# Indexed gathers and scatters of a routed feed-forward pass: padding slots given indices past a stated bound

**Profiler page.** One profiled execution on the slowest core, in us unless ns is written; L12 is line 12 of the kernel. 1 busy time (PEld: TensorE's weight loads), 2 busy tenths in 40 slices (PEclk: granted clock), 3 DMA queues, 4 the chain that ended last, 5 costly groups with the idle time before them and its releaser, 6 DMA issues.

```text
span 1618.4 us, 28043 instructions
## 1 busy us (share of the span) xinstructions
PE 1401.1 (87%) x9168; PEld 1091.7 (67%) x9168; DVE 1061.1 (66%) x1981; ACT 785.9 (49%) x2501; POOL 688.3 (43%) x991
## 2 busy tenths in 40 slices
PE   7988937779989899899899999998888889898884
PEld 4666623557777777777777777777777768675662
DVE  5633456668968888789888788798675420473335
ACT  1022216656756757767667667677564331102220
POOL 0266530354453552544644535634534500016662
PEclk9899969799999999999999999999998979889997
DMA  9222230020120211201211201201122331612334
GB/s 350 62 84 92 79 147 15 7 56 16 42 69 16 55 45 36 58 29 45 65 30 31 81 29 30 69 29 42 28 62 82 102 114 53 260 53 87 92 86 161
DMA packets 130957, 116.99 MB, mean 72 GB/s; under 512 B 58944, under 2 KB 115328, under 8 KB 130048
## 3 DMA queue, kind: packets, MB, share of 16 engines
q1 hardware_dynamic: 121216, 90.20, 17.6%
q0 software_dynamic: 9024, 24.65, 5.1%
q10 hardware_dynamic: 576, 0.34, 0.1%
HBM read 80.30 MB, written 34.87 MB: 71 GB/s over the span
## 4 chain that ended last, share of the span: by engine, by line
PE 66%; DVE 13%; ACT 6%; issue 6%; DMA 5%; POOL 3%; another core or an unknown queue 1%; SPq 0%; DVEq 0%; POOLq 0%; ACTq 0%
PE proj L1241 9%; PE low L1367 6%; PE tree L1367 5%; PE chain L556 5%; DVE big L2811 4%; PE gates L534 4%; PE low L534 3%; PE proj L1287 2%; PE chain L1453 2%; PE tree L1411 2%; PE tree L1436 2%; PE proj L1499 2%; PE proj L1281 2%; DVE x L903 2%; PE proj L523 2%
## 5 line engine op out<-in xcount | busy, mean ns | idle before, releaser
L3531 POOL TENSOR_TENSOR big<-big 128x512 f32<-128x512 f32 (+6 forms) x112 | 62.0, 553 | 386.2 <-PE low L1367 137.1
L2811 DVE SCALAR_TENSOR_TENSOR big<-proj,pall,big 128x1022 f32<-128x1022 f32 x129 | 164.5, 1275 | 13.9 <-ACT big L2093 7.8
L1241 PE MATMUL proj<-xT,wqkv 128*128 128x512 f32 x344 | 158.6, 604 | 6.7 <-DVE big L2811 6.0
L980 POOL DMA_INDIRECT inv<-xn_scr,gidx x94 | 91.1, 969 | 167.6 <-DVE sidx L841 107.0
L2967 DVE TENSOR_TENSOR KQ<-KQ,big 128x1024 f32<-128x1024 f32 x112 | 149.2, 1332 | 19.2 <-PE low L1367 11.8
L3533 POOL TENSOR_TENSOR big<-big 128x512 f32<-128x512 f32 x112 | 144.3, 1288 | 0.0
L1367 PE MATMUL low<-KQ,big 128*128 128x128 f32 x896 | 128.2, 288 | 12.6 <-ACT big L2252 5.5
L1367 PE MATMUL tree<-KQ,big 128*128 128x128 f32 x896 | 127.5, 287 | 10.6 <-issue 8.0
L1367 PEld LDWEIGHTS low<-KQ,big 128*128 128x128 f32 x896 | 114.3, 198 | 19.0 <-issue 14.7
L1367 PEld LDWEIGHTS tree<-KQ,big 128*128 128x128 f32 x896 | 115.5, 200 | 16.8 <-issue 13.8
L626 ACT COPY big<-proj 128x256 f32<-128x256 f32 x94 | 35.2, 374 | 166.8 <-PE proj L523 126.0
(11 more groups left out here) (307 smaller groups left out, 3562.3 us busy)
## 6 DMA issues: line engine op xcount, KB each, us to landing
big<-in_w_ex SPq DMA_DIRECT2D x2, 4864.0 KB, 20.3
big<-in_w_ex SPq DMA_DIRECT2D x2, 4256.0 KB, 18.9
big<-y_scr SPq DMA_DIRECT2D x8, 1024.0 KB, 8.0
m_img<-big SPq DMA_DIRECT2D x16, 512.0 KB, 3.2
inv<-t_img SPq DMA_DIRECT2D x16, 512.0 KB, 4.1
big<-t_img SPq DMA_DIRECT2D x16, 512.0 KB, 5.1
o_scr<-obuf SPq DMA_DIRECT2D x15, 512.0 KB, 4.1
wqkv<-in_wqkv SPq DMA_DIRECT2D x16, 384.0 KB, 3.6
```

The source lines that it names most:

```text
L980: ge.indirect_dma_start(out=xg[:, j % GOT, :], out_offset=None, in_=xn_scr[f], in_offset=bass.IndirectOffsetOnAxis(ap=gidx[:, j:j + 1], ax ...
L1241: m = te.matmul(place(h, j)[:, b, :], wqkv[:, h % 2, j, k, :], xT[:, k, b * T:(b + 1) * T], start=(k == 0), stop=(k == KB - 1))
L2811: ve.scalar_tensor_tensor(conv[:, :, d:T], place(h, j)[:, :, 0:T - d], pall[:, h, 4 * j + 3 - d:4 * j + 4 - d], conv[:, :, d:T], ALU.mult, ...
```

**Timings so far.**

| what | value |
| --- | --- |
| median of three runs | 1615.8 us |
| the profiled execution's own time | 1620.23 us |
| its span in the trace | 1618.4 us |
| PE busy | 1401.1 us (87%) |
| DVE busy | 1061.1 us (66%) |
| ACT busy | 785.9 us (49%) |
| POOL busy | 688.3 us (43%) |
| L980, gathers, POOL | 94 instructions, 91.1 us, mean 969 ns |
| L986, scatters, POOL | 94 instructions, 92.6 us, mean 985 ns |
| queue q0, software_dynamic | 9024 packets, 24.65 MB |

**Reference program.**

```python
def ffn(x, gate_w, w_gate, w_up, w_down, sw_gate, sw_up, sw_down):
    scores = softmax(x @ gate_w.T)                  # [1024, 16]
    topk_w, topk_idx = top_k(scores, 4)
    topk_w = topk_w / sum(topk_w)
    combine = zeros(T, E).at[arange(T)[:, None], topk_idx].add(topk_w)
    a = silu(einsum('th,ehi->tei', x, w_gate)) * einsum('th,ehi->tei', x, w_up)
    y = einsum('tei,eih->th', a * combine[:, :, None], w_down)
    return y + silu(x @ sw_gate) * (x @ sw_up) @ sw_down

x = x + 0.5 * ffn(layernorm(x), ...)
x = x + attention(layernorm(x), ...)
x = x + 0.5 * ffn(layernorm(x), ...)
```

**Change tried.** The indices of padding slots become values past a bound. For the gather the index is the token number, or, for a padding slot, at least 4099; for the scatter it is the pair number, or at least 4096. Both transfers state the last valid index and take indices beyond it as no error, so that such a slot moves nothing. `y_scr` loses its rows behind the 4096. Since a skipped row leaves its slot in `xg` as it was, the 8 tiles of `xg` are set to zero once before each pass (a memset of 128 x 2048 on GpSimd), and counts of a semaphore shift by one.

```diff
-        y_scr = [nc.dram_tensor(f"y_scr{f}", (TOPK * TOK + BLOCKS * P, H), F32, kind="Internal").ap() for f in range(2)]
+        y_scr = [nc.dram_tensor(f"y_scr{f}", (TOPK * TOK, H), F32, kind="Internal").ap() for f in range(2)]
...
                 ve.wait_ge(router, done + 33)
-                ve.tensor_scalar(gidx[:, 0:BLOCKS], which[:, 3, 0:BLOCKS], -1.0, 0.0, ALU.add, ALU.max).then_inc(rk_idx.sem, 1)
-                ve.tensor_scalar(which[:, 0, 0:BLOCKS], which[:, 3, 0:BLOCKS], -1.0, 0.0, ALU.add, ALU.max).then_inc(router, 1)
                 ve.scalar_tensor_tensor(which[:, 4, 0:BLOCKS], got, 0.0, spare, ALU.is_equal, ALU.mult).then_inc(router, 1)
-                ve.wait_ge(router, done + 35)
-                ve.scalar_tensor_tensor(which[:, 1, 0:BLOCKS], which[:, 0, 0:BLOCKS], float(TOPK), which[:, 2, 0:BLOCKS],
-                                        ALU.mult, ALU.add).then_inc(router, 1)
+                ve.wait_ge(router, done + 34)
+                ve.scalar_tensor_tensor(gidx[:, 0:BLOCKS], which[:, 3, 0:BLOCKS], -1.0, which[:, 4, 0:BLOCKS], ALU.add, ALU.add)\
+                    .then_inc(rk_idx.sem, 1)
+                ve.tensor_scalar(which[:, 0, 0:BLOCKS], which[:, 3, 0:BLOCKS], -1.0, float(TOPK), ALU.add, ALU.mult).then_inc(router, 1)
+                ve.tensor_tensor(which[:, 1, 0:BLOCKS], which[:, 2, 0:BLOCKS], which[:, 4, 0:BLOCKS], ALU.add).then_inc(router, 1)
                 ve.wait_ge(router, done + 36)
-                ve.tensor_tensor(sidx[:, 0:BLOCKS], which[:, 1, 0:BLOCKS], which[:, 4, 0:BLOCKS], ALU.add).then_inc(rk_idx.sem, 1)
+                ve.tensor_tensor(sidx[:, 0:BLOCKS], which[:, 0, 0:BLOCKS], which[:, 1, 0:BLOCKS], ALU.add).then_inc(rk_idx.sem, 1)
...
                 ge.indirect_dma_start(out=xg[:, j % GOT, :], out_offset=None, in_=xn_scr[f],
-                                      in_offset=bass.IndirectOffsetOnAxis(ap=gidx[:, j:j + 1], axis=0))\
+                                      in_offset=bass.IndirectOffsetOnAxis(ap=gidx[:, j:j + 1], axis=0), bounds_check=TOK - 1,
+                                      oob_is_err=False)\
                     .then_inc(s_g[j % GOT], 16)
...
                 ge.indirect_dma_start(out=y_scr[f], out_offset=bass.IndirectOffsetOnAxis(ap=sidx[:, j:j + 1], axis=0),
-                                      in_=ob[:, j % PUT, :], in_offset=None).then_inc(s_sc[j % PUT], 16)
-
+                                      in_=ob[:, j % PUT, :], in_offset=None, bounds_check=TOPK * TOK - 1, oob_is_err=False).then_inc(s_sc[j % PUT], 16)
+
+            if f:
+                ge.wait_ge(x_up, 8)
+            ge.memset(xg, 0.0).then_inc(att_zero, 1)
+            ge.wait_ge(att_zero, 2 if f == 0 else 5)
             ge.wait_ge(s_xn, 64 * (f + 1))
             ge.wait_ge(*rk_idx.of(f, 1))
...
-    out[:, 160:160 + BLOCKS] = TOPK * TOK + np.arange(BLOCKS) * P + p
+    out[:, 160:160 + BLOCKS] = TOPK * (TOK + 1) + np.arange(BLOCKS) * P + p
```

More of the change, by code:

```diff
@@ L375, in sync @@
             rows_in(sy, 0)
-            sy.wait_ge(att_zero, 3)
+            sy.wait_ge(att_zero, 4)
             sy.dma_start(t_img.rearrange("s q x -> (s q x)").rearrange("(p x) -> p x", p=P), inv[:, 0:BN * IMAGE * 16 // P])\
@@ L1306, in g_sT @@
                 if h == 0:
-                    te.wait_ge(att_zero, 3)
+                    te.wait_ge(att_zero, 4)
                 te.transpose(G[0:4 * BN, 0:P], s_in[:, :, :].rearrange("p c j -> p (c j)"), ident[:, :]).then_inc(sT.sem, 1)
@@ L2800, in attention_ve @@
         def attention_ve(ve):
-            ve.wait_ge(att_zero, 3)
+            ve.wait_ge(att_zero, 4)
             ve.wait_ge(zeroed, 2)
```

**Forecast.** The prediction took TensorE to set the pace inside both feed-forward passes, GpSimd close behind. From 1615.8 us it took 2.6 (1.6 landing, 1 burst stall), giving 1613.2, rounded up to 1613.5 us, range 1606 to 1622.

**Outcome.** New time over old: 1.0087, so slower.

The change made the kernel slower: 1630.08 us against 1615.18 us (medians of ten runs each), a ratio of 1.0087 with a 95% interval of 1.0061 to 1.0113, which is 10 to 18 us.

The account below looks back on a forecast made before the run.

Parts of the forecast that it names:

- the cost of the bounded form: GpSimd's indexed transfers: instruction time taken as unchanged; sum of 1613.2 us rounded up to 1613.5 for some cost of the bound.
- Second step: Mid-pass in both feed-forward passes: TensorE sets the pace, 2.49 us a block; GpSimd, 2.56 us a pair, has little to spare.
- case for a slower kernel: Gather and scatter pairs: bounded form costs GpSimd 0.4 us more each, about 15 us a pass, 1645 us; slower given 0.18.
- the lead of eight tiles: GpSimd's gathers run ahead by a ring of eight tiles, taken off some 35 pairs in the slower estimate.
- The last scatter's landing: End of each pass, before the reading back: 2.41 us, estimated 0.8 us less as the last block is all padding; -1.6 us.
- The long stop in the burst of twelve gathers: About 17 us into each pass's burst, every engine stalls behind gather traffic; 0.5 us less in each pass, -1 us.
- A third less data: Each transfer list skips 1920 of 6016 slots; mid-pass, TensorE does not wait for this data; small-transfer overlap left at zero.
- the order of the index operations: Index lists: the first comes one short VectorE operation later, the second one earlier, within 0.2 us; counted as nothing.
- the zeroing alone: Zeroing of the gather tiles: hidden in the 53.48 us for which GpSimd waits for the indices.

**Why the prediction was wrong.**

**Cause.** The loss of 0.87% (interval 0.61 to 1.13%, about 14 us) comes from stating a last valid index at all; skipping isn't needed for it. With only the bounded form, every index valid and nothing skipped, the kernel was 0.78% slower (0.46 to 1.11%). With the two bounds held in registers, so that no MOVE stands between a wait and its transfer, it was 0.21% slower (0.01 to 0.42%).

**The step that failed: the cost of the bounded form.** The prediction took the instruction time as unchanged and rounded its sum up by 0.3 us for the bound, without a reason for that size; the bounded form alone cost 0.78%, 11 us between the medians. Two things grew on GpSimd. A gather takes 1.03 us instead of 0.97 and a scatter 1.02 instead of 0.99. And the semaphore wait now sits on the MOVE: from the end of VectorE's copy to the start of the scatter that waits for it passed 0.29 us before, 0.78 us after, and 0.27 us with the bounds in registers. This second one is the larger. Without the MOVE, but with the longer instructions, a block in the stretch where gathers and scatters alternate took 2.99 us as before; with it 3.03 to 3.06 us, and 3.08 to 3.09 us with the whole change. An estimate: about ten such waits in each pass at 0.49 us make 10 us. The kernel with the bounds written into each transfer and the one with the bounds in registers lie 9 us apart by their ratios (3 to 15 us), but their passes only 1.4 us in one trace of each. The Trainium skill, page Perfetto Trace Analysis, section "DMA Instruction — SWDGE (GPSIMD)", says that such an instruction is decoded and pushed into a wait queue, where it waits for its semaphores. The trace agrees so far as a transfer that carries its own wait starts 0.27 to 0.30 us after the release; that a MOVE ahead of it keeps this preparation from being done during the wait is argued, not shown.

**Second step: TensorE was said to set the pace in the middle of a pass, with 2.49 us a block, and GpSimd to have a little to spare.** That is so only in the last blocks, where scatters stand alone. Where gathers and scatters alternate, GpSimd issues without a gap for three or four pairs, then all engines stop, so that a block took 2.99 us before and 3.07 us after. With 17 gathers fewer in each pass the stops all but went, a block took 2.5 us, and the kernel took 1584.95 us against 1611.25. With gathers that move no row the stops stayed (1624.7 us). So GpSimd's work was on the path there, through the stops. The waits of 1.55 us in GpSimd's timeline before were the sign of it. The prediction's case for a slower kernel was drawn up on the right engine, but with 0.4 us more for each transfer and 15 us a pass (its own terms give between about 10 and 24 us, by how the lead of eight tiles is counted); measured were 0.03 to 0.06 us on each and 0.49 us at each wait, 4 to 5 us a pass in the trace.

**What stays open.** The passes of the two traces differ by 9.3 us, against a timed loss of about 14 us; with the bounded form alone it is 3.9 us in the passes against a timed 11 us. The attention part, whose code is the same, took 1231.9 to 1243.1 us, longer in the traces in which TensorE was longer at 1.2 GHz. The four traces with a stated bound have 1238.5 to 1243.1 us there, and those without 1231.9, 1232.9, 1235.2 and 1240.8 us. So a part of the timed loss may come through the clock in code that the change doesn't touch; no run separates this.

**The gains.** The last scatter's landing was to get 0.8 us shorter: it went from 2.41 to 2.10 us, 0.3 us, and is 2.43 us with the bounded form alone. The reading back behind it grew from 4.86 to 5.30 us, and from the last scatter's start to the end of the kernel it was 22.90 us for 22.73: no gain. The long stop in the burst of twelve gathers was to end 0.5 us earlier in each pass: in both, ScalarE woke 16.57 us after the first gather instead of 17.2 us. The size is right, but perhaps by luck, since it isn't shown to be an effect of skipping: with the bounded form alone, nothing skipped, ScalarE woke after 14.3 us. VectorE's first copy of a block's result came 12.8 us after the first gather there, against 17.1 before and 14.4 with the change. The pass got no shorter in any of them.

**What was right.** A third less data (24.65 to 16.82 MB) on queues that were not the limit brought no gain that shows; the order of the index operations moved the first gather by 0.08 us; the zeroing alone changed the time by nothing that can be measured (ratio 1.0019, interval 0.9991 to 1.0048).

**What to carry to other kernels.**

In this kernel the cost of an indexed transfer was GpSimd's issue, not the bytes: skipping slots saves only what waits for the data, so look first whether anything does. Before an option of an instruction is added, look for what else it puts into the queue: an instruction that takes over the wait lengthened every real wait here by 0.49 us, and a constant put into a register once avoided it. Where an engine is busy back to back with such transfers and everything stops at intervals, try taking work from that engine: 34 gathers fewer, on an engine that was busy for 43% of the time, were worth 26 us.

**What the runs showed of the hardware.**

- An indexed transfer of 128 rows of 1 KB held GpSimd for 0.97 us (gather) or 0.99 us (scatter) with 0.30 us between two of them, and for 1.03 and 1.02 us with a bound. A gather of which every index was past the bound took 1.03 us as well. The Trainium skill, page DMA: Bandwidth & Descriptors, section "SWDGE vs HWDGE vs iDMA", says that on this path software on GpSimd computes the descriptors; the trace agrees so far as the time doesn't follow the data.
- From the end of the awaited copy to the start of an indexed transfer passed 0.27 to 0.29 us, and 0.77 to 0.78 us where a MOVE stood between the wait and the transfer, at every such wait of the last blocks in all traces.
- Skipping left the number of packets at 9024 and only made them smaller, and a scatter that moves nothing still took 2.10 us from its start to its landing.
- While GpSimd issues indexed transfers with no gap beyond 0.30 us, engines that wait for TensorE can start up to 3.2 us after the trace says that TensorE was done, and then wake together. It came with and without the data of the gathers, and but once when 17 gathers a pass were left out and GpSimd had gaps. The ends of matmuls in a trace are modelled, so whether the signal or the matmul itself was late stays open, and so does the shared resource.
- The attention part, whose code is the same in all these kernels, took 1231.9 to 1243.1 us from one trace to another, the longer the more of it TensorE spent at a granted 1.2 GHz (about 129 to 142 us of it up to 1235.2 us, 144 to 155 us from 1238.5 us on); a difference of 10 us between two single spans says little here.
